# One-hots of a graph network kept in DRAM between the spline pass and the attention passes, instead of being made again in each layer

## The diff under test

The spline pass, which compares its one-hots anyway, now has ScalarE cast each group's to bf16, PE turn it and ScalarE copy it back, and stores both (256 KB a group) in a table in DRAM. In the attention layers `build`, `turn_hot` and the copies are gone. SyncE loads each group's turned one-hot (128 KB) behind its window of `er_table`, and after those of all four groups the four plain ones (128 KB each); ScalarE widens the plain one to f32. `look_up` moves from the end of PE's step to ahead of `multiply(i, p, 0)`, and its products have a PSUM bank of their own.

```diff
         if g >= HOTS:
             dve.wait_ge(self.used, g - HOTS + 1)
+            if self.halved is not None:
+                dve.wait_ge(self.halved, g - HOTS + 1)
         if self.mode != "spline":
             v.tensor_tensor(self.oh[:, k, :, 0, :], iota, dstl, ALU.is_equal).then_inc(self.hot, 1)
...
+        halved, hot_turned, hot_kept = ph.sem("halved"), ph.sem("hot_turned"), ph.sem("hot_kept")
+        hot_stored = [ph.sem(f"hot_stored{k}") for k in range(2)]
+        hb = ph.sb("hb", [P, 2, 2, TPG, WIN], BF16)
+        ps_hot = ph.ps("ps_hot", [P, 4 * P])[:, 0:TPG * P // 2].bitcast(BF16).rearrange("p (t e) -> p t e", e=P)
+        e.halved = halved
...
+                def turn_hot(g):
+                    pe.wait_ge(halved, g + 1)
+                    if g:
+                        pe.wait_ge(hot_kept, g)
+                    for j in range(TPG):
+                        t = nc.tensor.transpose(ps_hot[:, j, :], hb[:, g % 2, 0, j, :], n.identb[:, :])
+                    t.then_inc(hot_turned, 1)
...
                             if kind == "group":
                                 e.multiply(pe, q)
+                                if q not in (0, NG):
+                                    turn_hot(q - 1)
+                            elif kind == "flush":
+                                turn_hot(q)
...
+                def halve_hot(g):
+                    act.wait_ge(e.hot, g + 1)
+                    if g >= 2:
+                        act.wait_ge(hot_stored[g % 2], 16 * (g // 2))
+                    nc.scalar.copy(hb[:, g % 2, 0, :, :], e.oh[:, g % HOTS, :, 0, :]).then_inc(halved, 1)
+
+                def store_hot(g):
+                    act.wait_ge(hot_turned, g + 1)
+                    nc.scalar.copy(hb[:, g % 2, 1, :, :], ps_hot).then_inc(hot_kept, 1)
+                    act.wait_ge(hot_kept, g + 1)
+                    act.wait_ge(halved, g + 1)
+                    act.dma_start(hot_table[g], hb[:, g % 2, :, :, :].rearrange("p a t e -> p (a t e)")).then_inc(hot_stored[g % 2], 16)
...
+        ohb_in = [ph.sem(f"ohb_in{k}") for k in range(2 * RING)]
+        oht_in = [ph.sem(f"oht_in{s}") for s in range(RING)]
...
-        ps_t = ps_turn[:, 0:TPG * P // 2].bitcast(BF16).rearrange("p (t e) -> p t e", e=P)
-        er_ps = ps_w[:, TPG * RING * H:TPG * RING * H * (1 + PARTS)]
+        er_ps = ps_turn[:, 0:TPG * RING * H * PARTS]
         ex_ps = ps_w[:, 0:TPG * RING * H].rearrange("p (k g h) -> p k g h", k=TPG, h=H)
         end_ps = ps_x[:, 0:2 * RING]
-        ps_iota = ps_w[:, 2 * P:3 * P]
...
                         base = sp.value_load(n.base[0:1, g0:g0 + 1], min_val=0, max_val=NP - WIN)
                         sp.wait_ge(er_done, g0 + 1)
                         sp.dma_start(erw[:, g0 % (2 * RING), :], er_table[bass.ds(base, WIN), :]).then_inc(er_in[g0 % (2 * RING)], 16)
+                        sp.wait_ge(er_done, g0 + RING + 1)
+                        sp.dma_start(oht[:, s, :, :].rearrange("p t e -> p (t e)"), hot_table[g0, :, TPG * WIN:2 * TPG * WIN]).then_inc(oht_in[s], 16)
+                    for s in range(RING):
+                        g0 = st * RING + s
+                        k = g0 % (2 * RING)
+                        sp.wait_ge(used[k], g0 // (2 * RING) + 1)
+                        sp.dma_start(ohb[:, k, :, :].rearrange("p t e -> p (t e)"), hot_table[g0, :, 0:TPG * WIN]).then_inc(ohb_in[k], 16)
 
...
 
-                def turn_hot(i, p, s):
-                    c = 4 * p + s
-                    pe.wait_ge(half_hot, i * 8 + (c + 1))
-                    pe.wait_ge(hot_t, i * 8 + (c + 2))
+                def look_up(i, p):
                     pe.wait_ge(x_ready, i * 2 + (p + 1))
-                    for j in range(TPG):
-                        t = nc.tensor.transpose(ps_t[:, j, :], ohb[:, RING * p + s, j, :], n.identb[:, :])
-                    t.then_inc(hot_turned, 1)
-
-                def look_up(i, p):
-                    pe.wait_ge(hot_t, i * 8 + (4 * p + 6))
-                    pe.wait_ge(scaled, i * 8 + (4 * p + RING))
-                    pe.wait_ge(parted, i * 2 + p)
                     for s in range(RING):
                         pe.wait_ge(er_in[RING * p + s], i * 16 + 16)
+                        pe.wait_ge(oht_in[s], i * 32 + (p * 16 + 16))
                         for j in range(TPG):
                             q = (s * TPG + j) * H * PARTS
...
                         node(kind, q)
                     for t in new_tiles:
                         quarter(t, 1)
+                    if not final:
+                        look_up(*after(i, p))
                     multiply(i, p, 0)
                     for t in new_tiles:
                         quarter(t, 2)
-                    if not final:
-                        turn_hot(*after(i, p), 0)
                     multiply(i, p, 1)
-                    if not final:
-                        for s in range(1, RING):
-                            turn_hot(*after(i, p), s)
                     for t in new_tiles:
                         quarter(t, 3)
-                    if not final:
-                        look_up(*after(i, p))
                     for t in new_tiles:
                         scores_of(t)
...
-                def look_up(i, p, new_tiles):
-                    def keep_turned(s):
-                        c = 4 * p + s
-                        act.wait_ge(hot_turned, i * 8 + (c + 1))
-                        act.wait_ge(er_done, i * 8 + (c + 1 + RING))
-                        nc.scalar.copy(oht[:, s, :, :], ps_t[:, :, :]).then_inc(hot_t, 1)
-
+                def widen(i, p, new_tiles):
                     for s in range(RING):
-                        act.wait_ge(hot[p], i * RING + (s + 1))
-                        nc.scalar.copy(ohb[:, RING * p + s, :, :], oh[:, RING * p + s, :, :]).then_inc(half_hot, 1)
-                        if s:
-                            keep_turned(s - 1)
-                        else:
+                        k = RING * p + s
+                        act.wait_ge(ohb_in[k], i * 16 + 16)
+                        act.wait_ge(used[k], i + 1)
+                        nc.scalar.copy(oh[:, k, :, :], ohb[:, k, :, :]).then_inc(hot[p], 1)
+                        if s == 0:
                             for t in new_tiles:
                                 keep_quarter(t, 2)
-                    keep_turned(RING - 1)
 
...
-                iota = ps_iota.unsqueeze(1).to_broadcast([P, TPG, WIN])
-
-                def build(i, p, s):
-                    k = RING * p + s
-                    dstl = n.c_dstl[:, bass.ds(i * (2 * RING * TPG) + k * TPG, TPG)].unsqueeze(2).to_broadcast([P, TPG, WIN])
-                    dve.wait_ge(used[k], i + 1)
-                    v.tensor_tensor(oh[:, k, :, :], iota, dstl, ALU.is_equal).then_inc(hot[p], 1)
...
                     link.check(KC)
                     dve.wait_ge(parted, i * 2 + (p + 1))
-                    if not final:
-                        build(*after(i, p), 0)
-                        build(*after(i, p), 1)
                     scale(i, p, 2)
                     if not first:
                         add(*before(i, p), 3)
-                    if not final:
-                        build(*after(i, p), 2)
-                        build(*after(i, p), 3)
                     scale(i, p, 3)
                     add(i, p, 0)
...
+    hot_table = nc.dram_tensor("hot_table", (GR, P, 2 * TPG * WIN), BF16).ap()
```

More of the change, by code:

```diff
@@ L646, in __init__ @@
         self.used, self.added, self.cleared = ph.sem("used"), ph.sem("added"), ph.sem("cleared")
-        self.hot = ph.sem("hot")
+        self.hot, self.halved = ph.sem("hot"), None
         self.g = ph.sb("g", [P, BUFS, TPG, width])
@@ L896, in _, with spline_pass @@
                         sp.wait_ge(stored, 16 * times.of["norm"])
-def spline_pass(nc, n, table, next_table, ht, ht_next):
+def spline_pass(nc, n, table, next_table, hot_table, ht, ht_next):
     main, extra = streamed(lambda q: [(k, q) for k in ("agg", "mix", "out", "turn")], 3)
@@ L948, in _ @@
                         for kind, q in order:
-                            if kind == "turn":
+                            if kind == "group":
+                                halve_hot(q)
+                                if q not in (0, NG):
+                                    store_hot(q - 1)
+                            elif kind == "flush":
+                                store_hot(q)
+                                for k in range(2):
+                                    act.wait_ge(hot_stored[k], 16 * ((q + 2 - k) // 2))
+                            elif kind == "turn":
                                 i, c = times.next(kind), CS[q]
@@ L1439, in attend_plan, with attend_layer @@
     return kinds, takes, tiles, splits, tail, redo
-def attend_layer(nc, n, l, table, er_table, table_next, er_next, flag_table, x_table, w_rel, ht, ht_next, out):
```

(23 more changed lines are left out.)

## What the kernel has to compute

```python
def _spline_conv(x, src, dst, u, W, root, b):          # block 2, twice
    h0, h1 = x @ W[0], x @ W[1]
    msg = (1.0 - u) * h0[src] + u * h1[src]
    agg = jax.ops.segment_sum(msg, dst, num_segments=n)
    return agg / jnp.maximum(deg, 1.0)[:, None] + x @ root + b
...
for l in range(3):                                      # block 4
    ht = jnp.einsum('nd,rdo->nro', h, W_rel[l])
    h_rel = jax.ops.segment_sum(ht[src, etype], dst, num_segments=n) + h @ W_loop[l] + b_rel[l]
    z = (h @ W_gat[l]).reshape(n, H, DH)
    el, er = jnp.sum(z * attn_l[l], axis=-1), jnp.sum(z * attn_r[l], axis=-1)
    e = jax.nn.leaky_relu(el[src] + er[dst], 0.2)
    ex = jnp.exp(e - jax.ops.segment_max(e, dst, num_segments=n)[dst])
    alpha = ex / jax.ops.segment_sum(ex, dst, num_segments=n)[dst]
    h_gat = jax.ops.segment_sum(alpha[:, :, None] * z[src], dst, num_segments=n)
    hc = jnp.concatenate([h_rel, h_gat.reshape(n, D) + b_gat[l]], axis=1) @ W_fuse + b_fuse
    h = jax.nn.relu(hc * gate if l == 0 else hc)
```

## Where the time went without the edit

| What | Before |
| --- | --- |
| Median time | 4191.81 us |
| The profiled execution's own time, and its span | 4194.75 us, 4192.4 us |
| Busy: PE, DVE, ACT, POOL | 2701.6, 2290.5, 866.1, 2783.8 us |
| Granted clock of TensorE, mean over the span | 0.814 of full speed |
| The three layers' gathers (L1554), 1248 of them | 1203.8 us busy, mean 965 ns; idle before them 690.8 us, of it 368.0 "issue" |
| The compare of a group (L1871), VectorE, in 2700:3100 | mean 684 ns |
| ScalarE's cast to bf16 (L1776) and copy of the turned (L1772), x312 each | 192.0 and 182.5 us; mean 621 and 585 ns |
| Gathers in 200 us: 2600:2800, 3200:3400 (with tiles); 3600:3800 (layer 2) | 147, 147; 157 |
| DMA share and GB/s there | 0.67, 204; 0.65, 199; 0.43, 116 |
| Gathers in 200 us of the spline pass, 800:1000 | 161 |

### Profiler output for the unedited kernel

One profiled execution on the slowest core, in us unless ns is written; L12 is line 12 of the kernel. 1 busy time (PEld: TensorE's weight loads), 2 busy tenths in 40 slices (PEclk: granted clock), 3 DMA queues, 4 the chain that ended last, 5 costly groups with the idle time before them and its releaser, 6 DMA issues. The chain is left out here.

```text
span 4192.4 us, 51351 instructions
## 1 busy us (share of the span) xinstructions
PE 2701.6 (64%) x15601; PEld 2089.4 (50%) x15601; DVE 2290.5 (55%) x5882; ACT 866.1 (21%) x1429; POOL 2783.8 (66%) x2930
## 2 busy tenths in 40 slices
PE   2565555656656666455665578887478877477776
PEld 2555543444434454333442566664366655366665
DVE  4233335444445545223334677874577776477776
ACT  1000010000000110111123234444224444322221
POOL 2777757777767777477773777771577773477773
PEclk8777777787778888667667789999789999778888
DMA  3222211222212222124435446664446664544442
GB/s 99 53 55 58 56 46 51 55 58 56 56 47 58 58 58 63 38 67 128 129 108 201 124 110 194 197 204 192 136 109 187 205 205 170 176 110 111 109 110 64
DMA packets 212183, 451.68 MB, mean 108 GB/s; under 512 B 110466, under 2 KB 130482, under 8 KB 202236
## 3 DMA queue, kind: packets, MB, share of 16 engines
q0 software_dynamic: 113152, 261.74, 24.3%
q10 hardware_dynamic: 14788, 106.26, 6.6%
q1 hardware_dynamic: 83926, 79.92, 5.8%
HBM read 277.80 MB, written 169.90 MB: 107 GB/s over the span
## 5 line engine op out<-in xcount | busy, mean ns | idle before, releaser
L1554 POOL DMA_INDIRECT att_g<-g_table,c_i x1248 | 1203.8, 965 | 690.8 <-issue 368.0
L663 POOL DMA_INDIRECT conv_g<-h_table,c_src x832 | 788.0, 947 | 299.7 <-issue 238.9
L696 PE MATMUL conv_sums<-conv_oh,conv_g 128*128 128x256 f32 x1664 | 569.0, 502 | 405.4 <-DMA conv_g<-h_table,c_src 378.0
L696 PEld LDWEIGHTS conv_sums<-conv_oh,conv_g 128*128 128x128 f32 x1664 | 396.1, 249 | 575.3 <-DMA conv_g<-h_table,c_src 479.4
L1619 PE MATMUL att_ps<-att_oh,att_g 128*128 128x128 f32 x2496 | 606.3, 328 | 63.0 <-DVE acc L1888 46.2
L1620 PE MATMUL att_ps<-att_oh,att_g 128*128 128x128 f32 x2496 | 529.2, 297 | 0.0
L663 POOL DMA_INDIRECT mean_g<-h_table,c_src x416 | 394.9, 949 | 173.8 <-issue 164.0
L1619 PEld LDWEIGHTS att_ps<-att_oh,att_g 128*128 128x128 f32 x2496 | 433.0, 214 | 145.0 <-issue 119.4
L663 POOL DMA_INDIRECT rel_g<-m_table,c_i x416 | 394.0, 947 | 162.8 <-issue 161.0
L1620 PEld LDWEIGHTS att_ps<-att_oh,att_g 128*128 128x128 f32 x2496 | 426.9, 214 | 0.0
L698 PE MATMUL mean_sums<-mean_oh,mean_g 128*128 128x128 f32 x832 | 222.1, 359 | 217.4 <-DMA mean_g<-h_table,c_src 206.9
(11 more groups left out here) (319 smaller groups left out, 4230.3 us busy)
## 6 DMA issues: line engine op xcount, KB each, us to landing
g_table<-att_st ACTq DMA_DIRECT2D x24, 2080.0 KB
g_table<-x ACTq DMA_DIRECT2D x24, 2080.0 KB
g_table<-rel_st SPq DMA_DIRECT2D x12, 2080.0 KB
g_table<-acc SPq DMA_DIRECT2D x12, 2080.0 KB, 8.7
att_g<-g_table,c_i POOLq DMA_INDIRECT x1248, 2.8
conv_g<-h_table,c_src POOLq DMA_INDIRECT x832
mean_g<-h_table,c_src POOLq DMA_INDIRECT x416
rel_g<-m_table,c_i POOLq DMA_INDIRECT x416
```

What stands on the lines that cost most here:

```text
L663: pool.indirect_dma_start(self.g[:, b, j, :], None, self.table, bass.IndirectOffsetOnAxis(ap=self.idx[:, t:t + 1], axis=0)).then_inc(part. ...
L696: ins = mm(self.ps[:, s, 0:2 * WIN], self.g[:, b, j, :], self.oh[:, k, j, :, :].rearrange("p a w -> p (a w)"), start=first, stop=last)
L1554: pool.indirect_dma_start(g[:, k, j, :], None, table, bass.IndirectOffsetOnAxis(ap=n.c_i16[:, t:t + 1], axis=0)).then_inc(part.got[k], 16)
```

## Timing with the edit

Slower: a run takes 4.3% more time than it did.

The changed kernel takes 4371.8 us (median of 4 runs, 4365.77 to 4377.59) against 4191.95 us for the kernel before, with a fourth run beside the three above: a ratio of 1.0427, 95% interval [1.0407, 1.0447]. The profiled execution's span is 4363.5 us, its mean granted clock 0.783 of full speed.

What follows compares the result with a forecast made beforehand. Gathers were taken to nearly set the pace; late look-up loads lengthen some 20 tile steps in each of two layers, +36 us, plus as much again in part, on 4191.95 us: 4222 us forecast, range 4140 to 4310.

Steps and rivals of the forecast that it cites:

- Where the time is bounded: Attention layers: gathers nearly set the pace, sixteen take at least about 20.2 us; lighter engines give back at most 60.9 us.
- The spline pass costs nothing: Spline pass: the additions fall on engines with room beside the gathers, so nothing was counted for them.
- The mechanism, PE held by loads behind the cut: Attention layers: PE waits for turned one-hots, loaded only after the cut, ahead of the first multiply; +36 us over tile steps.
- one chain from cut to cut: Attention step: issue, landing, look-up, multiplies, quarters, scores, turning x to next cut; 22.7 us with a tile, about 20.0 without.
- as much again in part: Tile steps: large stores beside the loads, at DMA share 0.67, likely delay landing; part of another 36 us added.
- The issue: SyncE after the cut: four more issues of 0.33 us between the four windows', the last leaving at 2715.7.
- The landing: Last turned one-hot lands 2.4 us after its issue, the time of a 256 KB transfer, at 2718.1.
- The clock: PE after the look-up: two multiplies priced at 2.2 us and two quarters at 1.1, with no lower clock mentioned.
- VectorE behind the late multiply: Attention layers: VectorE was said to lose 0.68 us of work a group; no term for its waiting on multiplies.
- Steps without tiles level with the gathers: Attention steps without a tile: the same chain gives about 20.0 us, level with the gathers, so nothing was added.
- The way to the other side: Attention layers: loads issue and land faster, VectorE isn't held, 60.9 us of buffer waits vanish: 4135 us; chance of faster 0.30.

## Looking back

### Why the direction was right and the size was wrong

**The main cause, shown.** The change slowed the kernel by 4.27%, from 4191.95 to 4371.8 us, because it put the look-up of the destination scores, with loads that start only behind the cut (the last of VectorE's products on the scores), ahead of the step's first multiply in PE's order. PE waited 299.8 us there for the turned one-hots; the multiplies behind ended late and gave their buffers back late, and GpSimd's waits for a buffer rose from 60.9 to 250.3 us, by 189.4, while the span rose by 171.1. With the look-up alone moved back behind the multiplies, and every load kept, the kernel took 4153.5 us and those waits 26.5 us. With the loads the look-up needs issued ahead of the cut instead, it took 4192.5 us.

**Where the time is bounded: right.** The forecast said that the gathers nearly set the pace, that a step of sixteen can't be shorter than 20.2 us, and that lighter engines can win back at most the 60.9 us of buffer waits. Three kernels hardly waited at the look-up: one with it moved back (4153.5 us), and two with the one-hots loaded only in a layer's first steps (the right ones of the later groups are left out), one with the look-up moved back (4145.2 us) and one with the small windows of the score table issued ahead of the cut (4143.8 us). They lie 37 to 52 us below the kernel before beside them, with buffer waits of 26.5, 2.6 and 10.5 us. Their steps without a tile of the next layer's table took 20.2 to 20.3 us in the mean, as forecast. Removing the compares, casts and turns brought about those 37 to 52 us, not the sum of their durations.

**The spline pass costs nothing: right.** The forecast counted nothing for it. 161 gathers fit in 200 us there, before and after; layer 0's first load leaves at 2308.9 us against 2310.3.

**The mechanism, PE held by loads behind the cut: right. Its size: wrong, and this is the step that failed.** The forecast followed one chain from cut to cut: landing of the last turned one-hot, look-up, multiplies, products of 512 columns, turning of x, scans. It made a step with a tile of the next layer's table 22.7 us long, and so added 36 us; one without a tile came to 20.0, so it added nothing; and for late landings it added "as much again in part". By its own terms that is 4228 us and up to 36 more, so the 4222 us that it named, with a range of 4140 to 4310, lies under its own sum. Measured from cut to cut in the traces (32 steps with a whole tile, 43 without):

| Mean us | Tile: forecast, measured | No tile: forecast, measured |
| --- | --- | --- |
| Cut to the look-up's end | 11.0, 12.1 | 11.0, 9.7 |
| Multiply of group 0 | 2.2, 4.0 | 2.2, 4.0 |
| Its end to the turning of x | 4.9, 5.4 | 2.2, 3.5 |
| Turning of x to the next cut | 4.6, 4.2 | 4.6, 4.6 |
| Step | 22.7, 25.7 | 20.0, 21.8 |

In the kernel before the steps took 21.7 and 20.7 us. So the tile steps lost 127 us and the others 44, together the 171 of the span. Four terms were too small, and the clock weighs most:
- *The issue.* The forecast added four issues of 0.33 us to the four windows' 4.73 us, 6.0 us in all. In a tile step at 2651 us of the changed kernel's trace the pairs take from 2652.86 to 2660.6, 7.7 us: the first one-hot's issue lasts 1.35 us, and the second leaves 3.5 us after the first.
- *The landing.* It was taken as 2.4 us from a 256 KB store in a quiet stretch. The plain one-hots, 128 KB each, take 3.5 us in the median, and the last turned one-hot of that step was in use 3.5 us after its issue began. The Trainium skill, in "DMA: Bandwidth & Descriptors", section "Anatomy of one DMA", gives about 2.0 us and the bytes at 436 GB/s for a DMA that GpSimd issues, which makes an estimate of 2.3 us for 128 KB; the measured 3.5 us, issued by SyncE beside gathers and stores, is above it, and the measurement decides. With both terms the last look-up begins 12.5 us after the cut, where the forecast had 10.4. Without a tile the loads came earlier than forecast: the look-up ended 9.7 us after the cut, not 11.0.
- *The clock, the largest term.* The forecast kept the multiply's 2.2 us of full speed. In that step PE stood nearly idle at the look-up (1.09 us busy in 5) and then ran the next 4.5 us at a granted clock of 0.50: the multiply took 4.3 us, and the product of 512 columns behind it 1.81 instead of 1.08. In the mean step the multiply took 4.0 us, with a tile or without. Over the three layers the same 6240 multiplies kept PE busy for 1567.5 us (674.2 + 583.4 + 309.9) instead of 1425.4 (606.3 + 529.2 + 289.9); with the look-up at the end it was 1459.2 (621.8 + 542.6 + 294.8). The Trainium skill, in "TensorE: Matmul & The Clock Gate", section "HAM oscillation — how this bites in real kernels", tells of a loop in which a wait for a DMA in every pass lowers the clock from 2.4 to 1.2 GHz, so that each pass begins cold. The trace agrees: 0.50 behind the stall, and a bf16 product of 128 columns of 0.31 us there against 0.22 at a granted clock of 1.00.
- *VectorE behind the late multiply, put at nothing.* VectorE works in order too. It can only add a group's sum once PE has multiplied it (it waited 570.9 us for that, against 23.3 before), and its work on finished nodes and the next step's scores (x) stand behind the addition. In 15 steps this holds a full reciprocal of 3.35 us. Eight of them have a tile and took 30.2 us instead of 23.3, seven have none and took 25.7 instead of 21.8; together they lost 82 of the 171 us, lateness and clock included. The step from which the forecast took its chain is of this kind. It took 23.5 us in the kernel before, more than the 22.7 forecast for the slower kernel, as PE waited 3.48 us in it for VectorE.

The step at 2651 us came out 7.9 us over the forecast, 30.6 us: issue, landing and clock make 2.1 + 2.1 + 0.7 = 4.9 of them, and most of the rest is PE's 3.67 us of waiting for VectorE's x.

**Steps without tiles level with the gathers: wrong.** They took 21.8 us in the mean, so the third layer lost time too. The look-up did not come later than forecast there; the multiply at the lower clock (1.8 us) and PE's wait for VectorE (1.1 us in the mean) made the difference to 20.0. The forecast had its lost time in two layers only, and in some 20 tile steps of each, where 16 hold a whole tile.

**The way to the other side: wrong as a condition for this kernel, right in its amount.** It said that with loads that land in time the buffer waits of 60.9 us vanish, for 4135 us (4131 by the subtraction). They did not land in time here. With nothing late and no one-hots loaded again, the kernel took 4143.8 us with the look-up in the change's own place, and 4145.2 with it at the end, so that place costs nothing by itself.

**The traffic is not the cause.** With the look-up at the end, loading the one-hots every time or only in the first steps makes 4153.5 or 4145.2 us. With them loaded only in the first steps, and the look-up early with the small windows of the score table behind the cut, it was still 4199.3 us; with those windows ahead of the cut, 4143.8.

What stays open is how the 189 us split between the late arrival, the lower clock behind it and VectorE's late start: the steps show what each took, but no run took one away without the others.

### What to carry to other kernels

Where an engine works in order, place a wait for a transfer by when the transfer can be there, which is counted from the semaphore that lets it be issued: issue of all that goes ahead of it on the queue, then landing at the stage's own DMA load. Two lines of order decided here between 4.3% slower and 0.9% faster with the same work and bytes. When a stall of some us is put in front of matmuls, price them at the lower clock as well, and follow the other engines that wait for those matmuls: what they have to do in order behind them comes late too. Check the chain on the step it is taken from; if it doesn't give that step's own length in the kernel before, a link is missing. And when one load in a chain needs a late semaphore (the flags), don't queue the others behind it.

### What the runs showed of the hardware that was not expected

- An issue on SyncE's queue is not a fixed price. A load of 128 KB took 0.43 us to issue in the median and up to 2.17 us, and in tile steps the next one left as late as 3.5 us after it.
- Even 3 KB windows hold PE when they are issued one by one behind the cut: 53.6 us of PE's waits in the run that loads, after a layer's first steps, only the flags and these windows there.
- With the look-up at the end, a DMA share of 0.84 in a stretch with tiles (257 GB/s) left the gathers at 153 in 200 us, more than the 147 of the kernel before at 0.67 and little less than the 156 without the repeated loads: the load on the DMA engines alone hardly slowed them.
- Where the gathers set the pace, VectorE waits for their rows: 306.2 us at the start of the steps with the look-up at the end, against 28.6 in the kernel before.
- A reciprocal of 128x512 f32 on VectorE took 3.35 us, where a product of the same shape took 0.69.
